# Hidden state written once and read by three taps: middle-tap weights in a tile of their own, vector work of the rows regrouped, and the idle products of TensorE counted row by row

## Chip, cores and metric

The kernel runs on the 8 cores of one Trainium2 chip. Each core works on 2 of the 16 images with all the weights. The metric is the device time of the slowest core in microseconds; each time below is a median of several executions, or a moment of one profiled execution.

## What is computed

One network of four stages per image (96 channels, 16x16 pixels): a row LSTM with a skip convolution, a group normalisation with a bilinear map, and twice an attention with a mixture of four experts. The change touches the first two stages and the weight preparation that is done beside them:

```python
def step(carry, h_row):
    _h, c = carry
    s = lax.conv_general_dilated(_h, w1, (1,), ((1, 1),), dimension_numbers=('NCW', 'OIW', 'NCW')) + h_row
    o, f, i, g = jnp.split(jax.nn.sigmoid(s), 4, axis=1)
    c = f * c + i * g
    _h = o * jnp.tanh(c)
    return ((_h, c), _h)
...
_, out_h = lax.scan(step, init, h_rows)
skip = lax.conv_general_dilated(out_h, w_skip * mask_skip, ...) + b_skip[None, :, None, None]
return x + skip
...
x = x + _L1_conv_ref(_gn(x), L1_conv_Vv, L1_conv_Vh)
t = _to_tokens(x)
t = t + _L2_attn_ref(_ln_t(t), ...)
```

`h_row` is the input convolution of the row, `w1` a convolution of width 3 over the hidden state of the row above (48 channels). `_L1_conv_ref` multiplies by two 16x16 matrices, each the product of 16 reflections.

## The kernel before

The program is written engine by engine, with semaphores; nothing is reordered by a scheduler. The order of each engine's instructions is the order in which its block issues them.

**The rows.** The loop over the 16 image rows, r = 0 to 15, is a recurrence. For row r TensorE adds the hidden products (`hidden_gates`, L540 to L554) to the input products that `input_gates` (L525) has put into PSUM one row earlier; gates G and F share one bank, I and O another. ScalarE applies the sigmoid to G and F together (`zero_gf`, L358), then to I (L362) and O (L364). VectorE multiplies forget gate and cell (`kept`, L1071), makes the new cell with a scan (L1074), ScalarE takes its tanh (L366), and VectorE multiplies it by the output gate, into `hid`. `hid` has 112 partitions: 0 to 47 hold the hidden row at columns 1 to 16 (L1086, semaphore `hid_first`), and 64 to 111 hold it again one column to the left (L1088, semaphore `hid_done`). With that second copy one product covers two taps of the convolution: `ws[:, 0]` holds the weights of tap 0 in its lower and of tap 1 in its upper partitions, `ws[:, 1]` those of tap 2, with zeros above. A row's hidden products are thus 2 for each gate, 8 in all; the profile shows each fp32 product as two instructions.

**Beside the rows.** TensorE also issues the skip products (`skip`, groups of rows in `SKIP_ROWS`), the transposes of the image, `select_rows` and `map_sums` for the reflections, half of the map's products (`mix`), and at each row's end products of a tile of zeros that nobody reads (`keep_warm`, L515): 4 of them up to row 9 and 3 after it, 11 and two short ones ahead of row 0's gates, 3 between these and row 1's input gates and 3 behind those. VectorE has, before `kept`, the work of `beside_gates(r)` (L1021): the reflections (`REFL_PLAN`, 2 or 3 in a row of rows 3 to 9), the adding of the skips, the low halves of the split weights (`low_part`, L994), the rounding and splitting of the experts' second bias (`round_b2` L1012, `split_b2` L1017), `spatial_map` (L998), `separate_sums` and the first `image_stats`. ScalarE rounds the high halves of the weights after the tanh (L352), and copies `refl_rows` (row 11, L374) and the first transposed image (row 10, L344).

**After the rows.** VectorE ends the statistics, adds the last skip (L980), takes group means by way of TensorE (L1104 to L1111), makes `centred` and `mixed`, and begins the token statistics `norm_stats(0, b)` (L1129). The attention of layer 0 follows.

**Loads.** SP issues all weights in one queue: the first and second part of `lstm_w`, `const`, then `att_w` and `ffn_w` of each layer.

Of the kernel before, what the change touches and what calls it, by code (L numbers as in the profile page):

```python
# [6 lines left out]
F32 = mybir.dt.float32  # L7
# [9 lines left out]
T = H * W  # L17
# [24 lines left out]
SKIP_ROWS = ((0, 4), (4, 8), (8, 11), (11, 15), (15, 16))  # L42
STAT_ROWS = ((0, 11), (11, 15), (15, 16))
# [28 lines left out]
def build(nc, x_d, lstm_d, const_d, vecs_d, att_d, ffn_d, out_d):  # L72
    ctx = ExitStack()
    with ctx:
# [13 lines left out]
        lstm_w = sb("lstm_w", [GM, LSTM_N])  # L88
        const = sb("const", [128, CONST_N])
# [3 lines left out]
        def part(blob, at, name, rows=slice(None)):  # L93
# [9 lines left out]
        ws = part(lstm_w, LSTM_AT, "ws").rearrange("p (t q m) -> p t q m", t=2, q=NGATE)  # L103
        wskip = part(lstm_w, LSTM_AT, "wskip")
# [87 lines left out]
        lstm_first, lstm_loaded, x_loaded, const_loaded, vec_loaded = (sem(n) for n in (  # L192
            "lstm_first", "lstm_loaded", "x_loaded", "const_loaded", "vec_loaded"))
# [3 lines left out]
        gf_mm, i_mm, o_mm, gf_done, i_done, o_done, kept_done, cell_done, tanh_done, hid_first, hid_done = (sem(n) for n in (  # L197
            "gf_mm", "i_mm", "o_mm", "gf_done", "i_done", "o_done", "kept_done", "cell_done", "tanh_done", "hid_first", "hid_done"))
# [31 lines left out]
        REFL_PLAN = (None, None, None, (0, 3), (3, 6), (6, 8), (8, 10), (10, 12), (12, 14), (14, 16)) + (None,) * 6  # L230
# [10 lines left out]
        def gf_bank(r): return 2 * (r % 2)  # L241
# [90 lines left out]
        def _(act):  # L332
# [22 lines left out]
            for r in range(H):  # L355
# [20 lines left out]
                if r == 10:  # L376
                    copy_image(0)
# [131 lines left out]
        def _(pe):  # L509
# [30 lines left out]
            def hidden_gates(r):  # L540


                for pair in ((G, F), (I, O)):
                    if G in pair:
                        pe.wait_ge(hid_first, r)
                        pe.wait_ge(hid_done, r)
                    for q in pair:
                        mm(gate_out(r, q), ws[:, 1, q, :], hid[:, r, :, 2:W + 2], start=False, stop=False,  # L548
                           skip_group_check=True)
                    for q in pair:  # L550
                        last = mm(gate_out(r, q), ws[:, 0, q, :], hid[:, r, :, 0:W], start=False, stop=True,  # L551
                                  skip_group_check=True)
                        if q != G:
                            last.then_inc((gf_mm, gf_mm, i_mm, o_mm)[q], 1)  # L554

            def skip(g):

                r0, r1 = SKIP_ROWS[g]
                pe.wait_ge(hid_first, r1)
# [11 lines left out]
            def mix(k, b, at=0, n=T):  # L571
# [4 lines left out]
                if k == 0 and b == 0:  # L576
                    pe.wait_ge(ones_copied, 1)
                last = mm(bank[MIX_BANK[b]][0:C, at:at + n], image_T[:, k, b, :], spatial[:, k, at:at + n],
                          start=k == 0 and at == 0, stop=k == TB - 1, skip_group_check=True)
# [23 lines left out]
            keep_warm(7, 11)  # L603
# [3 lines left out]
            keep_warm(7, 3)  # L607
            input_gates(1)
            keep_warm(7, 3)
            pe.wait_ge(hid_zeroed, HID_ZEROS)  # L610
            pe.wait_ge(lstm_loaded, 16)
            for r in range(1, H):
# [7 lines left out]
                if r == 9:  # L620
                    pe.wait_ge(skip_add, 2)
                    pe.wait_ge(const_loaded, 16)
                    transpose_image(0)
                if r == 10:

                    pe.wait_ge(refl_step, REFL_STEPS)
                    select_rows(0)
                    select_rows(1)
                if r == 11:
                    select_rows(2)  # L630
                if r == 12:
# [5 lines left out]
                if r < 10:  # L637
                    keep_warm(7, 4)
                elif r < 15:
                    keep_warm(5, 3)  # L640
                else:
                    keep_warm(gf_bank(14), 3)
# [306 lines left out]
        def _(dve):  # L949
# [71 lines left out]
            def beside_gates(r):  # L1021
# [16 lines left out]
                for g in range(len(SKIP_ROWS) - 2):  # L1038
                    if SKIP_ROWS[g][1] == r - 1:
                        add_skip(g)  # L1040
                if r == 10:
                    low_part(0, 0, 0)
                    dve.wait_ge(setup, SETUP_N)
                    copy(ones_r[:], ones_r[:].bitcast(F32)).then_inc(b2_done, 1)
                    dve.wait_ge(const_loaded, 16)
                    round_b2(0)
                if r == 11:
                    low_part(0, 0, 1)
                    low_part(0, 1, 0)
# [3 lines left out]
                if r == 13:  # L1053
                    low_part(0, 1, 1)
                    separate_sums()
                if r == 15:
                    low_part(0, 1, 2)
                    split_b2(1)
                if r == 14:
                    dve.wait_ge(skip_add, 3)  # L1060
                    image_stats(0, 0)
                    image_stats(0, 1).then_inc(gn_part, 1)
                    round_b2(1)
                    split_b2(0)
# [387 lines left out]
```

## Time and profile before

| | us |
|---|---|
| median of 3 runs (lowest to highest) | 153.85 (153.37 to 153.88) |
| profiled execution, its own time | 153.77 |
| its span on the slowest core, core 3 | 152.0 |
| spans of the 8 cores | 150.6 to 152.0 |
| TensorE busy in that span | 142.6 (94%) |
| VectorE, ScalarE, GpSimd busy | 92.9, 82.3, 19.9 |
| idle products (L515, 113 of them) | 36.5 |

The span runs from the first to the last instruction of a core; the execution's own time is 1.8 us more. The rows fill the time from 6.6 to 43.9 us on core 3, the group normalisation that to 48.2 us, the token statistics that to 51 us. Row 1's hidden products start at 9.65 us on core 3 and at 8.43 us on core 4, whose span is 150.6 us. SP issues the second part of `lstm_w` at 1.18 us and `const` at 1.64 us.

TensorE counts as busy while it multiplies zeros, so its share says nothing of what bounds the rows. What does is the order of events within a row: which of the two things TensorE waits for before a row's first hidden product comes last, the last idle product ahead of it in its own queue or the vector engine's write of `hid`.

### The profile page before, as it was taken

Reading aid. Unit: us, or ns where it says so; the run is one execution under the profiler, and the core shown is the slowest. Engines: PE = TensorE matmul, PEld = TensorE weight load, DVE = VectorE, ACT = ScalarE, POOL = GpSimd, SP = SyncE. Lnnn points to the kernel's source line nnn. Section 1 sums busy time; section 2 is a strip of 40 time slices with the busy share of each in tenths; the row PEclk is TensorE's granted clock in tenths of the full one; section 3 lists DMA queues with packets and bytes.
Section 4 is the critical chain, followed back from the end, with each engine's and each line's share of the span. In section 5 each row is a group of like instructions: output and inputs, shape, how many; then the busy total and the mean of one; then the engine's idle time right before and its main releaser. Section 6 shows DMA issues by size and latency. Waiting matters only on the chain.

```text
span 152.0 us, 3843 instructions; the slowest of 8 cores (150.6 to 152.0 us)
## 1 busy us (share of the span) xinstructions
PE 142.6 (94%) x1509; PEld 117.9 (78%) x1509; DVE 92.9 (61%) x366; ACT 82.3 (54%) x225; POOL 19.9 (13%) x40
## 2 busy tenths in 40 slices
PE   6999899999789799999999999999999899999991
PEld 5667567778466478876789999988677678999990
DVE  3147887877778769743238857796277413853711
ACT  3033556675477375747545545856662754564541
POOL 7612000000001300001040141000000104014000
PEclk9999999999999999999999999999999999999998
DMA  5999950000000000000000000000000000000001
GB/s 142 204 299 306 335 192 0 6 0 4 0 4 2 0 0 0 4 0 4 0 0 0 4 0 2 0 4 2 0 0 4 0 0 0 4 0 0 4 0 52
DMA packets 1377, 6.01 MB, mean 40 GB/s; under 512 B 176, under 2 KB 400, under 8 KB 1104
## 3 DMA queue, kind: packets, MB, share of 16 engines
q1 hardware_dynamic: 1200, 5.54, 12.2%
q10 hardware_dynamic: 160, 0.23, 0.7%
q8 instruction: 12, 0.20, 0.5%
q14 instruction: 5, 0.04, 0.1%
HBM read 5.57 MB, written 0.20 MB: 38 GB/s over the span
## 4 chain that ended last, share of the span: by engine, by line
PE 73%; DVE 16%; ACT 5%; issue 3%; POOL 0%; DVEq 0%
PE psum L832 13%; PE psum L515 13%; PE psum L813 5%; PE psum L767 4%; PE psum L817 4%; PE psum L814 4%; DVE i_cell L1074 2%; PE psum L742 2%; PE psum L676 2%; PE psum L680 2%; PE psum L758 2%; ACT cell_tanh L366 2%; PE psum L706 2%; PE psum L751 2%; DVE i_kept L1071 2%
## 5 line engine op out<-in xcount | busy, mean ns | idle before, releaser
L515 PE MATMUL psum<-idle 128*128 128x512 f32 (+1 forms) x113 | 36.5, 446 | 1.2 <-DVE idle L954 1.2
L448 ACT ACTIVATE act_h<-psum,ffn_w 128x256 f32<-128x256 f32 x48 | 22.5, 473 | 18.1 <-PE psum L817 18.1
L832 PE MATMUL psum<-ffn_w,act_h 128*128 128x96 f32 x192 | 27.9, 271 | 0.0
L832 PEld LDWEIGHTS psum<-ffn_w,act_h 128*128 128x128 f32 x192 | 25.0, 191 | 0.1
L515 PEld LDWEIGHTS psum<-idle 128*128 128x128 f32 x113 | 20.7, 205 | 5.0 <-DVE idle L954 1.2
L813 PE MATMUL psum<-xh,w_high 128*128 128x256 f32 x48 | 17.3, 361 | 0.2
L817 PE MATMUL psum<-xl,w_high 128*128 128x256 f32 x48 | 13.8, 288 | 0.0
L310 POOL TENSOR_TENSOR ln_rstd<-ln_var,half_neg 128x2 f32<-128x2 f32 x8 | 5.6, 698 | 61.1 <-DVE ln_var L1136 61.0
L814 PE MATMUL psum<-xh,w_low 128*128 128x256 f32 x48 | 13.5, 280 | 0.0
L416 ACT ACTIVATE neg_high<-psum,const 112x256 fp32r<-112x256 f32 x24 | 9.8, 472 | 4.9 <-PE psum L680 4.8
L431 ACT ACTIVATE probs_T<-psum 128x384 f32<-128x384 f32 x24 | 10.1, 492 | 3.9 <-PE psum L758 3.9
L1159 DVE TENSOR_REDUCE blk_max<-psum 128x6 f32<-128x768 f32 x12 | 11.3, 953 | 1.2 <-PE psum L715 1.0
L548 PEld LDWEIGHTS psum<-hid,lstm_w 112*48 112x48 f32 x120 | 5.6, 123 | 8.0 <-DVE hid L1086 6.9
L1240 DVE SCALAR_TENSOR_TENSOR tok<-psum,gate,tok 128x96 f32<-128x96 f32 x28 | 7.6, 313 | 5.7 <-PE psum L832 5.4
L1152 DVE TENSOR_TENSOR qk_split<-psum,neg_high 112x512 fp32r<-112x512 f32 x12 | 8.3, 690 | 4.2 <-ACT neg_high L416 4.0
L358 ACT ACTIVATE zero_gf<-psum 112x32 f32<-112x32 f32 x16 | 3.2, 199 | 13.4 <-PE psum L551 9.3
L813 PEld LDWEIGHTS psum<-xh,w_high 128*128 128x128 f32 x48 | 9.2, 191 | 1.5 <-issue 1.4
L817 PEld LDWEIGHTS psum<-xl,w_high 128*128 128x128 f32 x48 | 9.0, 188 | 0.3
L814 PEld LDWEIGHTS psum<-xh,w_low 128*128 128x128 f32 x48 | 9.2, 191 | 0.0
L316 POOL TENSOR_TENSOR g_exp<-euler,g_diff 128x8 f32<-128x8 f32 x4 | 6.5, 1636 | 19.3 <-DVE g_diff L1203 19.3
L548 PE MATMUL psum<-hid,lstm_w 112*48 112x32 f32 x120 | 6.9, 212 | 2.2 <-DVE hid L1088 2.0
L366 ACT ACTIVATE cell_tanh<-i_cell 48x32 f32<-48x32 f32 x16 | 3.6, 227 | 7.5 <-DVE i_cell L1074 7.5
(177 smaller groups left out, 308.6 us busy)
## 6 DMA issues: line engine op xcount, KB each, us to landing
ffn_w<-in_ffn SPq DMA_DIRECT2D x2, 1544.0 KB, 16.4
att_w<-in_att SPq DMA_DIRECT2D x2, 432.0 KB, 11.9
const<-in_const SPq DMA_DIRECT2D x1, 761.5 KB, 8.4
lstm_w<-in_lstm SPq DMA_DIRECT2D x1, 252.4 KB, 6.9
lstm_w<-in_lstm SPq DMA_DIRECT2D x1, 252.0 KB, 3.8
image<-in_x ACTq DMA_DIRECT2D x1, 192.0 KB, 4.0
out<-out_sb SPq DMA_DIRECT2D x2, 96.0 KB, 1.7
vecs<-in_vecs ACTq DMA_DIRECT2D x1, 34.0 KB, 6.7
```

The costliest lines, as they stand in the source:

```text
L416: last = nc.scalar.activation(neg_high[:, b, j % 2, a, :], own_bank(b, QK[j])[0:GM, a * T:(a + 1) * T], ACT.Copy, scale=neg)
L431: nc.scalar.activation(probs_T[:, b, h, :], own_bank(b, SCORES[h // 2][h % 2])[:, 0:3 * HALF], ACT.Exp, scale=QK_SCALE[l]).then_inc(exp_do ...
L448: nc.scalar.activation(act_h[:, b, i % 3, :], own_bank(b, HIDDEN[i % 2])[:, 0:T], ACT.Gelu, bias=part(ffn_w[l], FFN_AT, "b1")[:, i:i + 1]) ...
L515: mm(bank[at][:, 0:n], idle[:, 0:HALF], idle[:, 0:n], start=True, stop=True)
L548: mm(gate_out(r, q), ws[:, 1, q, :], hid[:, r, :, 2:W + 2], start=False, stop=False, skip_group_check=True)
L813: mm(out, w1_high[l][:, w], xh[:, cols], start=True, stop=False)
L814: mm(out, w1_low[l][:, w], xh[:, cols], start=False, stop=False)
L817: mm(out, w1_high[l][:, w], xl[:, cols], start=False, stop=True).then_inc(h_mm[b], 1)
L832: last = mm(out[:, t, :], act_h[:, b, i % 3, t * HALF:(t + 1) * HALF], part(ffn_w[l], FFN_AT, "w2")[:, i * C:(i + 1) * C], start=False, st ...
L1152: tt(qk_split[:, b, j, :, :].rearrange("p a t -> p (a t)"), own_bank(b, QK[j])[0:GM, :], neg_high[:, b, j % 2, :, :].rearrange("p a t -> p ...
L1159: nc.vector.tensor_reduce(blk_max[:, b, 2 * j:2 * j + 2, :], pair, AX.X, ALU.max).then_inc(s_max[b], 1)
L1240: last = stt((last_tok if final else tok)[:, at, :], out[:, t, :], gate_scalar[:, at, e, :], tok[:, at, :], ALU.mult, ALU.add)
```

## The change

- `hid` is written once a row (L1088 and `hid_first` are gone). The upper partitions stay zero. Three taps of products read it, `taps[0]`, `taps[1]` and `taps[2]`, each over 112 partitions: 3 products for each gate, 12 a row.
- The middle tap has a tile `ws_mid`, loaded by two more transfers of SP between `lstm_w` and `const` (48 and 64 partitions, 768 bytes each); TensorE waits for them before row 1.
- Idle products: 9 in place of 11 at the start, then 5 and 2 in place of 3 and 3; rows 1 to 7 have 3, and rows 8 to 15 have 2, 3, 3, 1, 1, 2, 2, 3.
- Skips in 4 groups of 8, 4, 3 and 1 rows; VectorE adds the first two in rows 11 and 13. The statistics are cut at rows 12 and 15.
- Reflections: 2 in each of rows 3 to 10. `select_rows` is in row 11, `transpose_image(0)` in row 12, its copy on ScalarE in row 12, and `mix(0, 1)` and `mix(0, 0)` are whole (256 columns), in rows 13 and 14.
- `low_part(0, 0, 0)` moves from row 10 to row 14. Pieces 0, 1 and 2 of `low_part(0, 1, .)` move behind the rows: ahead of the last skip's add, behind `bn_aggr`, and ahead of the token statistics. Both `round_b2` go behind `gn_square`, both `split_b2` ahead of the first `normalise_heads` of the attention.

```diff
-SKIP_ROWS = ((0, 4), (4, 8), (8, 11), (11, 15), (15, 16))
-STAT_ROWS = ((0, 11), (11, 15), (15, 16))
+SKIP_ROWS = ((0, 8), (8, 12), (12, 15), (15, 16))
+ADD_ROWS = (11, 13)
+STAT_ROWS = ((0, 12), (12, 15), (15, 16))
...
+        ws_mid = sb("ws_mid", [GM, NGATE, FEAT])
...
+        taps = (ws[:, 0, :, :], ws_mid[:], ws[:, 1, :, :])
...
-        REFL_PLAN = (None, None, None, (0, 3), (3, 6), (6, 8), (8, 10), (10, 12), (12, 14), (14, 16)) + (None,) * 6
+        IDLE_ROWS = (0,) + (3,) * 7 + (2, 3, 3, 1, 1, 2, 2, 3)
+        REFL_PLAN = (None,) * 3 + tuple((j, j + 2) for j in range(0, H, 2)) + (None,) * 5
...
+            first, end = LSTM_AT["ws"]
+            middle = (first + end) // 2
+
+            for rows, source in ((slice(0, FEAT), lstm_d[G1:GM, first:middle]), (slice(FEAT, GM), lstm_d[FEAT:GM, middle:end])):
+                sp.dma_start(ws_mid[rows, :, :].rearrange("p q m -> p (q m)"), source).then_inc(ws_loaded, 16)
...
-                if r == 10:
+                if r == 12:
                     copy_image(0)
...
                     if G in pair:
-                        pe.wait_ge(hid_first, r)
                         pe.wait_ge(hid_done, r)
-                    for q in pair:
-                        mm(gate_out(r, q), ws[:, 1, q, :], hid[:, r, :, 2:W + 2], start=False, stop=False,
-                           skip_group_check=True)
-                    for q in pair:
-                        last = mm(gate_out(r, q), ws[:, 0, q, :], hid[:, r, :, 0:W], start=False, stop=True,
-                                  skip_group_check=True)
-                        if q != G:
-                            last.then_inc((gf_mm, gf_mm, i_mm, o_mm)[q], 1)
+                    for tap in range(3):
+                        for q in pair:
+                            last = mm(gate_out(r, q), taps[tap][:, q, :], hid[:, r, :, tap:tap + W], start=False, stop=tap == 2,
+                                      skip_group_check=True)
+                            if tap == 2 and q != G:
+                                last.then_inc((gf_mm, gf_mm, i_mm, o_mm)[q], 1)
...
-            keep_warm(7, 11)
+            keep_warm(7, 9)
...
-            keep_warm(7, 3)
+            keep_warm(7, 5)
             input_gates(1)
-            keep_warm(7, 3)
+            keep_warm(7, 2)
...
+            pe.wait_ge(ws_loaded, 16 * 2)
...
-                if r in (12, 13):
-                    mix(0, 1, (r - 12) * HALF, HALF)
-                if r in (14, 15):
-                    mix(0, 0, (r - 14) * HALF, HALF)
...
+                if r in (13, 14):
+                    mix(0, 14 - r)
+                keep_warm(7 if r < 11 else 5 if r == 11 else 4 if r < 15 else gf_bank(14), IDLE_ROWS[r])
...
-                tt(hid[0:FEAT, r + 1, :, 1:W + 1], o, c_tanh, ALU.mult).then_inc(hid_first, 1)
-                if r + 1 < H:
-                    tt(hid[G1:GM, r + 1, :, 0:W], o, c_tanh, ALU.mult).then_inc(hid_done, 1)
+                tt(hid[0:FEAT, r + 1, :, 1:W + 1], o, c_tanh, ALU.mult).then_inc(hid_done, 1)
...
+            low_part(0, 1, 0)
             add_skip(len(SKIP_ROWS) - 1)
...
+            low_part(0, 1, 1)
             dve.wait_ge(gn_mm, 1)
...
+            round_b2(0)
+            round_b2(1)
             dve.wait_ge(gn_mm, 2)
...
+            low_part(0, 1, 2)
             for b in range(B):
                 dve.wait_ge(mix_tr, b + 1)
                 norm_stats(0, b)
...
+                    split_b2(0)
+                    split_b2(1)
                     normalise_heads(l, 0)
```

TensorE's queue for one plain row (row 6 is one), before. `48x32` is the output of a gate product, `x2` the two gates of a pair:

```order
L548 MATMUL psum<-hid,lstm_w 48x32 x2
L551 MATMUL psum<-hid,lstm_w 48x32 x2
L548 MATMUL psum<-hid,lstm_w 48x32 x2
L551 MATMUL psum<-hid,lstm_w 48x32 x2
L532 MATMUL psum<-image,lstm_w 48x32 x2
L534 MATMUL psum<-image,lstm_w 48x2x15 x2
L532 MATMUL psum<-image,lstm_w 48x32 x2
L534 MATMUL psum<-image,lstm_w 48x2x15 x2
L515 MATMUL psum<-idle 128x512 x4
```

The same row after the change (its line numbers are those of the changed kernel):

```order
L557 MATMUL psum<-hid,lstm_w 48x32 x2
L557 MATMUL psum<-hid,ws_mid 48x32 x2
L557 MATMUL psum<-hid,lstm_w 48x32 x4
L557 MATMUL psum<-hid,ws_mid 48x32 x2
L557 MATMUL psum<-hid,lstm_w 48x32 x2
L541 MATMUL psum<-image,lstm_w 48x32 x2
L543 MATMUL psum<-image,lstm_w 48x2x15 x2
L541 MATMUL psum<-image,lstm_w 48x32 x2
L543 MATMUL psum<-image,lstm_w 48x2x15 x2
L524 MATMUL psum<-idle 128x512 x3
```

Four gate products are added, two of them ahead of the G and F gates' completion, and one idle product is gone.

VectorE's queue behind the last row, before (`gn_stats` to `ln_st` is the group normalisation and the first token statistics):

```order
L985 BN_STATS gn_stats<-image 96x6 x2
L980 SCALAR_TENSOR_TENSOR image<-psum,lstm_w,image 96x2x16
L985 BN_STATS gn_stats<-image 96x6 x2
L1101 BN_AGGR gn_mv<-gn_stats 96x2 x2
L1104 TENSOR_TENSOR gn_dev<-gn_mv,psum 96x2
L1105 TENSOR_SCALAR gn_neg_mean<-psum 96x2
L1108 SCALAR_TENSOR_TENSOR gn_square<-gn_dev,gn_mv 96x1 x2
L1111 TENSOR_SCALAR gn_var<-psum 96x2
L1116 SCALAR_TENSOR_TENSOR centred<-mix_ones,gn_neg_mean,psum 96x256 x2
L1121 SCALAR_TENSOR_TENSOR mixed<-centred,gn_rstd,image 96x256 x2
L1129 BN_STATS ln_st<-psum 128x6 x2
```

And after:

```order
L982 BN_STATS gn_stats<-image 96x6 x2
L991 TENSOR_TENSOR w_low<-ffn_w,w_high 128x256
L977 SCALAR_TENSOR_TENSOR image<-psum,lstm_w,image 96x2x16
L982 BN_STATS gn_stats<-image 96x6 x2
L1087 BN_AGGR gn_mv<-gn_stats 96x2 x2
L991 TENSOR_TENSOR w_low<-ffn_w,w_high 128x256
L1091 TENSOR_TENSOR gn_dev<-gn_mv,psum 96x2
L1092 TENSOR_SCALAR gn_neg_mean<-psum 96x2
L1095 SCALAR_TENSOR_TENSOR gn_square<-gn_dev,gn_mv 96x1 x2
L1009 CAST b_high<-ffn_w 2x384 x2
L1100 TENSOR_SCALAR gn_var<-psum 96x2
```

The queue goes on with `centred`, `mixed`, one more `w_low` of 512 columns, and `ln_st`. Three `w_low` and two `b_high` instructions now stand in front of instructions that the group normalisation needs.

## Rows read from the trace of the kernel before

The rows are of core 3, the slowest.

**Rows 1.** Timeline, image row 6 (start, us, engine, line, operation, count).

```profile
20.90 0.28 PE L548 MATMUL psum<-hid,lstm_w 112*48 112x32 f32 x4 [0.21 <-DVE hid L1088]
...
20.98 0.29 PE L551 MATMUL psum<-hid,lstm_w 112*48 112x32 f32 x4
...
21.54 0.19 DVE L1071 TENSOR_TENSOR i_kept<-zero_gf,i_cell 48x32 f32<-48x32 f32 x1
...
21.74 1.19 PE L515 MATMUL psum<-idle 128*128 128x512 f32 x4
21.84 0.28 DVE L1074 TENSOR_TENSOR_SCAN i_cell<-zero_gf,i_kept 48x64 f32<-48x64 f32 x1
...
22.41 0.19 DVE L1086 TENSOR_TENSOR hid<-out_gate,cell_tanh 48x32 f32<-48x32 f32 x1
22.63 0.19 DVE L1088 TENSOR_TENSOR hid<-out_gate,cell_tanh 48x32 f32<-48x32 f32 x1
...
22.97 0.28 PE L548 MATMUL psum<-hid,lstm_w 112*48 112x32 f32 x4
```

**Rows 2.** Timeline of DVE, `kept` of rows 1 and 15 (16 such rows).

```profile
10.30 0.19 DVE L1071 TENSOR_TENSOR i_kept<-zero_gf,i_cell 48x32 f32<-48x32 f32 x1 [1.22 <-ACT zero_gf L358]
...
42.69 0.19 DVE L1071 TENSOR_TENSOR i_kept<-zero_gf,i_cell 48x32 f32<-48x32 f32 x1
```

**Rows 3.** Timeline of PE, row 8's skip product to row 9's start.

```profile
25.87 0.46 PE L562 MATMUL psum<-hid,lstm_w 112*96 112x128 f32 x2
26.09 1.18 PE L515 MATMUL psum<-idle 128*128 128x512 f32 x4
27.20 0.28 PE L548 MATMUL psum<-hid,lstm_w 112*48 112x32 f32 x4
```

**Rows 4.** Timeline, the copies and the map of rows 11 and 12.

```profile
31.76 0.33 ACT L344 ACTIVATE image_T<-psum 128x192 f32<-128x192 f32 x1
...
32.45 0.19 DVE L1071 TENSOR_TENSOR i_kept<-zero_gf,i_cell 48x32 f32<-48x32 f32 x1
...
33.97 0.21 ACT L374 ACTIVATE refl_rows<-psum 128x48 f32<-128x48 f32 x1
...
35.00 0.19 DVE L1071 TENSOR_TENSOR i_kept<-zero_gf,i_cell 48x32 f32<-48x32 f32 x1
```

**Rows 5.** Timeline of DVE from the last skip to the first token statistics.

```profile
44.31 0.25 DVE L980 SCALAR_TENSOR_TENSOR image<-psum,lstm_w,image 96x32 f32<-96x32 f32 x1
...
45.62 0.15 DVE L1104 TENSOR_TENSOR gn_dev<-gn_mv,psum 96x2 f32<-96x2 f32 x1 [0.42 <-PE psum L649]
...
46.65 0.16 DVE L1111 TENSOR_SCALAR gn_var<-psum 96x2 f32<-96x2 f32 x1 [0.42 <-PE psum L653]
...
47.70 0.88 DVE L1121 SCALAR_TENSOR_TENSOR mixed<-centred,gn_rstd,image 96x256 f32<-96x256 f32 x2
48.66 0.43 DVE L1129 BATCH_NORM_STATS2 ln_st<-psum 128x6 f32<-128x96 f32 x2
```

**Rows 6.** Groups by tile (ns min/median/max): low halves, `b2` work, `mixed`.

```profile
L994 DVE TENSOR_TENSOR w_low<-ffn_w,w_high x8: 416/554/693, 32.0 to 101.9; 128x256 fp32r<-128x256 f32 x4, 128x512 fp32r<-128x512 f32 x2, 128x516 fp32r<-128x516 f32 x2
L1012 DVE CAST b_high<-ffn_w x2: 332/336/341, 30.0 to 39.1; 2x384 fp32r<-2x384 f32 x2
L1017 DVE SCALAR_TENSOR_TENSOR b_split<-b_high,const,ffn_w x2: 600/603/606, 39.5 to 42.1; 2x384 fp32r<-2x384 f32 x2
...
L1121 DVE SCALAR_TENSOR_TENSOR mixed<-centred,gn_rstd,image x2: 477/480/482, 47.7 to 48.1; 96x256 f32<-96x256 f32 x2
```

**Rows 7.** Timeline of DVE, the wait in the first attention.

```profile
67.61 0.23 DVE L1172 RECIPROCAL den<-psum 128x12 f32<-128x12 f32 x1 [1.65 <-PE psum L777]
```

**Rows 8.** DMA issues (KB each, us to landing).

```profile
const<-in_const SPq DMA_DIRECT2D x1, 761.5 KB, 8.4
lstm_w<-in_lstm SPq DMA_DIRECT2D x1, 252.4 KB, 6.9
```

**Rows 9.** Windows: row 14, core 3 (length, busy by engine, PEclk).

```profile
38.71:41.53 2.82, 2.00 (x37) 1.51 (x37) 2.30 (x9) 0.86 (x5) 0.00 (x0) 1.00 0.00 0
```

More of the change, by code:

```diff
@@ L189, in build @@
         gate = sb("gate", [128, TILES, NE])
-        lstm_first, lstm_loaded, x_loaded, const_loaded, vec_loaded = (sem(n) for n in (
-            "lstm_first", "lstm_loaded", "x_loaded", "const_loaded", "vec_loaded"))
+        lstm_first, lstm_loaded, ws_loaded, x_loaded, const_loaded, vec_loaded = (sem(n) for n in (
+            "lstm_first", "lstm_loaded", "ws_loaded", "x_loaded", "const_loaded", "vec_loaded"))
         att_loaded = [sem(f"att_loaded{l}") for l in range(LAYERS)]
@@ L196, in build @@
         hid_zeroed, idle_set, masked_w, setup = (sem(n) for n in ("hid_zeroed", "idle_set", "masked_w", "setup"))
-        gf_mm, i_mm, o_mm, gf_done, i_done, o_done, kept_done, cell_done, tanh_done, hid_first, hid_done = (sem(n) for n in (
-            "gf_mm", "i_mm", "o_mm", "gf_done", "i_done", "o_done", "kept_done", "cell_done", "tanh_done", "hid_first", "hid_done"))
+        gf_mm, i_mm, o_mm, gf_done, i_done, o_done, kept_done, cell_done, tanh_done, hid_done = (sem(n) for n in (
+            "gf_mm", "i_mm", "o_mm", "gf_done", "i_done", "o_done", "kept_done", "cell_done", "tanh_done", "hid_done"))
         skip_mm, skip_add = sem("skip_mm"), sem("skip_add")
@@ L569, in transpose_image, with mix @@
                 last.then_inc(img_tr, 1)
-            def mix(k, b, at=0, n=T):
+            def mix(k, b):
                 pe.wait_ge(img_copied, k + 1)
@@ L577, in mix @@
                     pe.wait_ge(ones_copied, 1)
-                last = mm(bank[MIX_BANK[b]][0:C, at:at + n], image_T[:, k, b, :], spatial[:, k, at:at + n],
-                          start=k == 0 and at == 0, stop=k == TB - 1, skip_group_check=True)
+                last = mm(bank[MIX_BANK[b]][0:C, 0:T], image_T[:, k, b, :], spatial[:, k, :],
+                          start=k == 0, stop=k == TB - 1, skip_group_check=True)
                 if k == TB - 1:
@@ L619, in _ @@
                         skip(g)
-                if r == 9:
-                    pe.wait_ge(skip_add, 2)
+                if r == 11:
+                    pe.wait_ge(refl_step, REFL_STEPS)
                     pe.wait_ge(const_loaded, 16)
+                    for k in range(3):
+                        select_rows(k)
+                if r == 12:
+                    pe.wait_ge(skip_add, 1)
                     transpose_image(0)
[L624 to L631, printed above, removed]
-                    map_sums()
-                if r in (12, 13):
-                    mix(0, 1, (r - 12) * HALF, HALF)
-                if r in (14, 15):
-                    mix(0, 0, (r - 14) * HALF, HALF)
[L637 to L642, printed above, removed]
+                    map_sums()
+                if r in (13, 14):
+                    mix(0, 14 - r)
+                keep_warm(7 if r < 11 else 5 if r == 11 else 4 if r < 15 else gf_bank(14), IDLE_ROWS[r])
             skip(len(SKIP_ROWS) - 1)
@@ L1036, in beside_gates @@
                     reflect_dot(end - 1)
[L1038 to L1046, printed above, removed]
+                if r in ADD_ROWS:
+                    add_skip(ADD_ROWS.index(r))
                 if r == 11:
                     low_part(0, 0, 1)
-                    low_part(0, 1, 0)
                 if r == 12:
@@ L1053, in beside_gates @@
                 if r == 13:
-                    low_part(0, 1, 1)
                     separate_sums()
+                if r == 14:
+                    low_part(0, 0, 0)
+                    dve.wait_ge(setup, SETUP_N)
+                    copy(ones_r[:], ones_r[:].bitcast(F32)).then_inc(b2_done, 1)
                 if r == 15:
[L1057 to L1060, printed above, removed]
+                    dve.wait_ge(skip_add, 2)
                     image_stats(0, 0)
                     image_stats(0, 1).then_inc(gn_part, 1)
-                    round_b2(1)
-                    split_b2(0)
             dve.wait_ge(hid_zeroed, HID_ZEROS)
```

2 lines of the change are left out of this document (1 added, 1 removed).

## The prediction, made before the changed kernel ran

> **What bounds the kernel now.** I read the timeline of the image rows first. In a plain row, row 6 [rows 1], the first hidden product starts at 20.90 us and row 7's at 22.97: a step of 2.07 us. The reader is to see two chains that end together. One goes through the other engines: 0.64 us from the start to `kept` (21.54), 0.30 to the scan (21.84), 0.57 to the first write of `hid` (22.41), 0.22 to the second (22.63), which ends at 22.82, and 0.15 on to row 7's product; together 2.07. The other is TensorE's own queue: 16 gate products take 0.84 (to 21.74), four idle products 1.19, to 22.93. Taking away only one of the two gives little, and the change touches both.
>
> Then I read `kept` over all rows: 10.30 in row 1 and 42.69 in row 15 [rows 2], 32.39 us for 14 steps, where 14 plain ones would be 28.98. The difference of 3.4 us is in rows with more work beside the gates. Last comes the stretch behind the rows [rows 5], where VectorE waits only in small gaps.
>
> **A plain row after.** Removed: the second write, 0.22. Added on that chain: two gate products ahead of G's and F's completion. A group of two starts 0.08 to 0.09 after the one before it (20.90, 20.98) [rows 1]; so +0.09. The chain becomes 2.07 - 0.22 + 0.09 = 1.94. I's and O's products end 0.18 later against their old place and O's sigmoid 0.09 later against the tanh, which had room. TensorE's queue: four more products, two groups of 0.09, so 0.84 + 0.18 = 1.02 up to the idle ones; three of these take 1.19 less one product of 512 columns, which is 0.21 at the full granted clock (2.4 GHz) [rows 9], so 0.98. That makes 2.00 if the last one has to end; but where the queue was the later chain, row 9's first product started at 27.20 although four idle products from 26.09 ended at 27.27 [rows 3], 0.07 ahead. So 1.93. I take 1.94, and 2.00 as the upper end.
>
> Here a page speaks against the change. [Rows 1] have the four instructions of a group in 0.09, 0.022 each. The Trainium skill, "TensorE: Matmul & The Clock Gate", Part 1, names a floor of about 25 ns start to start, but about 62 ns for each matmul where its sequencer's microcode decodes them. By the second figure the four added instructions would cost 0.25 on the chain (an estimate from that page), more than the write gives. The trace agrees with the first.
>
> **The other rows.** In steps from `kept` to `kept`:
> - Rows 1 to 8, seven plain steps: 7 x 1.94 = 13.58.
> - Row 8 to 9: the skip has 256 columns. With 128 it holds the queue for 0.22 (25.87 to 26.09) [rows 3], so now 0.43, with two idle products: 1.02 + 0.43 + 0.77 - 0.07 = 2.15.
> - Rows 9 to 11: 3.88. VectorE's two reflections in rows 3 to 10 now fit ahead of `kept`, as the two in row 6 did [rows 1]; three did not. In row 11 the large add and a low half of 0.42 [rows 6] just fit.
> - Row 11 to 12: 2.55, as now (32.45 to 35.00) [rows 4]. `spatial_map` waits for ScalarE's copy of `refl_rows` (33.97), which follows the tanh and a rounding, and the write of `hid` has no part in that. No gain.
> - Row 12 to 13: ScalarE gets the image copy, 0.33 [rows 4], behind a rounding; by 1.94 plus what sticks out, 0.17: 2.11.
> - Row 13 to 14: a low half of 0.69 [rows 6] and the cast of `ones_r` about fill the room, and TensorE's queue (map product of 256 columns, 0.43, two idle) is level: 1.97.
> - Row 14 to 15: TensorE's queue bounds, with the same content: 2.15.
>
> Sum 28.39 against 32.39: **4.0 us less**. Nearly half comes from the plain part of each step, the rest from work that leaves these rows: `b2` and the low halves of `w1`, 0.34 + 0.34 + 2 x 0.60 + 2 x 0.42 + 0.69 [rows 6], 3.4 us in all.
>
> **What the moved work costs later.** Five instructions go into the group normalisation [rows 5]. The first low half, 0.42, stands ahead of the last skip's add (44.31), where no idle is shown: +0.42. The second, 0.42, meets a wait of 0.42 ahead of `gn_dev`: 0. Two `round_b2` of 0.34 meet a wait of 0.42 ahead of `gn_var`: +0.26. The low half of 0.69 comes between `mixed`, which ends at 48.58, and `ln_st` at 48.66: +0.61. That is 1.29 if nothing overlaps. But successors begin a little before their predecessor's end: two `mixed` of 0.48 [rows 6] take 0.88 together [rows 5], 0.08 less than their sum. Each of the five has such a seam, 0.4 in all. I take **+0.9**; the ends are 0.5, with a seam on both sides of each, and 1.3. Both `split_b2`, 1.2 us, go into a wait of 1.65 ahead of `den` [rows 7]: nothing, with 0.45 to spare; that cover is TensorE's, and if it went they would cost what sticks out.
>
> **The start.** Ahead of row 1 there is one idle product less, and two fewer ahead of row 0, which lets row 0's chain begin earlier. Row 1's first hidden product is 0.64 ahead of `kept`, at 9.66 [rows 1, 2]; one product is 0.21 at 2.4 GHz, 0.43 at 1.2, so -0.3, and +0.09 for its two new gate products: **-0.2**. Upper end: `ws_mid` is issued ahead of `const`, which lands at 1.64 + 8.4 = 10.04 us, and behind the second part of `lstm_w`, at 1.18 + 6.9 = 8.08 [rows 8]. If it came with `const`, row 1 would start 0.4 later than now, +0.5 with the gates. I take it near the first, as 86 KB are little beside 762 KB. Lower end -0.5. The later weights move back by as much; each is first read rows after it lands, so nothing.
>
> Sum: -4.0 + 0.9 - 0.2 = **-3.3 us**. The profiled execution took 153.77, 0.08 below the median of 153.85, so about 150.5 is forecast.
>
> **Rivals.**
> 1. *TensorE's queue becomes the bound.* Then each of the ten plain steps is 2.00 or a little more, and the queue-bound ones grow likewise: 13 x 0.08 = 1.0 more, and 0.3 of filler at its upper end: 151.8. For it: both chains are level in [rows 1]. Against it: the 0.07 of [rows 3].
> 2. *The clock falls, and the kernel is slower.* Rows 11 and 12 have one idle product each in about 4.5 us, where every row had three or more. The granted clock was 1.00 in row 14 with TensorE busy 2.00 of 2.82 us [rows 9], the emptiest row now. If it fell to 1.2 GHz there, rows 12 to 14 would pay: the 1.02 of gates, the map product and the idle ones double, less the part that others hide; row 13's queue of 2.15 would become about 3.7, the same for row 14, and row 12 about +1.1: 1.5 + 1.5 + 1.1 = 4.1, then 0.3 in what follows. Time 153.77 - 3.3 + 4.4 = 154.9. It decides once the low clock lasts longer than two rows. Against it: gate products are a quarter more, and they follow one another without a gap for 1.02 of each row.
>    The Trainium skill, same page, Part 1, says that an idle array is put back to 1.2 GHz and that activity releases it. No row here shows such a fall.
> 3. *The work only moves.* The filler costs all of its 1.3, the weights come late (+0.5), plain steps are 2.02, and rows 12 to 15 keep their length: -4.0 + 1.1 + 1.0 + 1.3 + 0.5 = -0.1. Time 153.7, no change. Against it: several upper ends at once.
>
> **Chances.** Forecast 0.68, with its own range of 149.5 to 151.3; rival 1 0.16; rival 2 0.08; rival 3 and what lies about it 0.08. The likeliest gives the time, 150.5. The range takes the forecast's lower end (start -0.5 and filler 0.5 make 149.8, 0.3 more for rows that gain more) and reaches up over rival 1: 149.4 to 152.3. A measurement can tell about 0.5% here, 0.77 us. Faster by more than that: the forecast, rival 1 and a part of rival 3, 0.87. Slower: rival 2's part beyond 154.6, 0.07. Between: 0.06.
>
> **What would show it.** Right: plain steps of 1.93 to 1.95 between `kept` rows; 28.4 us from `kept` of row 1 to that of row 15; the step from row 11 to 12 still 2.55; from the last `hid` to `ln_st` 0.9 us more than now; `den` still with a wait ahead of it; row 1 at 9.3 to 9.5 us on a core whose clock rises late. Wrong: hidden products that start right behind idle ones with steps of 2.0; a PEclk below 1.00 behind row 11; an `ln_st` that waits for something other than VectorE; row 1 released by a DMA.

## The result: 7% slower, and the profile after

| | before | after |
|---|---|---|
| median of 4 runs, us | 153.87 (153.37 to 154.04) | 164.75 (163.97 to 165.28) |
| ratio, 95% interval | | 1.0712 (1.0649 to 1.0775) |
| the profiled execution; span of its slowest core | 153.77; 152.0 | 164.96; 163.2 |
| TensorE matmuls | 1509 | 1606 |

The prediction, 150.5 us with a range to 152.3, was wrong. The spans and granted clocks of the cores in the profile after:

```profile
core 0: 149.8 us, clock 1.000
core 1: 150.6 us, clock 1.000
core 2: 163.2 us, clock 0.906
core 3: 150.3 us, clock 0.999
...
core 5: 162.1 us, clock 0.905
core 6: 149.3 us, clock 0.998
```

The forecast of 150.5 us for the execution means 148.7 for the slowest core's span, as the two differ by 1.8. Six cores take 149.3 to 150.6 us; two are 12 us longer, at a mean clock of 0.905. In each of the four executions two or three cores are like that (0.895 to 0.916, 160.8 to 163.5 us), and which ones changes. The kernel before has single cores with a lower clock too (0.954 and 0.957), but in only 2 of its 57 executions on record (160.24 and 160.80 us). Windows of core 2 (length, busy by engine, PEclk, DMA share, GB/s):

```profile
16.00:20.00 4.00, 3.17 (x62) 2.21 (x60) 2.41 (x15) 1.88 (x8) 0.00 (x0) 1.00 0.98 318
22.00:24.00 2.00, 0.90 (x39) 0.79 (x35) 1.54 (x10) 1.53 (x6) 0.00 (x0) 1.00 0.10 35
24.00:28.00 4.00, 3.61 (x48) 2.62 (x48) 1.69 (x12) 1.49 (x6) 0.00 (x0) 0.82 0.02 4
28.00:52.00 24.00, 24.00 (x299) 19.02 (x298) 9.49 (x39) 9.06 (x35) 0.00 (x0) 0.50 0.01 2
52.00:60.00 8.00, 7.99 (x31) 5.90 (x31) 5.75 (x24) 4.70 (x18) 0.72 (x1) 0.67 0.00 0
```

The clock falls to 0.50 (1.2 GHz) in row 8, at 26.5 us, and stays there until 57.3 us, through all image rows left and most of the group normalisation, although TensorE is shown busy for 24.00 of 24.00 us. Behind the fall a row takes 3.3 us instead of 1.9. What came ahead of it stands in TensorE's timeline of core 2:

```profile
16.01 0.26 PE L543 MATMUL psum<-image,lstm_w 96*48 96x30 f32 x4
17.10 0.96 PE L524 MATMUL psum<-idle 128*128 128x512 f32 x3 [0.83 <-issue]
...
22.65 0.25 PE L543 MATMUL psum<-image,lstm_w 96*48 96x30 f32 x3
24.39 0.23 PE L543 MATMUL psum<-image,lstm_w 96*48 96x30 f32 x1 [1.49 <-issue]
24.55 0.96 PE L524 MATMUL psum<-idle 128*128 128x512 f32 x3
```

and in that of core 5, where the idle products of row 5 already lengthen:

```profile
17.28 0.96 PE L524 MATMUL psum<-idle 128*128 128x512 f32 x3 [1.30 <-issue]
...
19.19 1.49 PE L524 MATMUL psum<-idle 128*128 128x512 f32 x3
20.61 0.38 PE L557 MATMUL psum<-hid,lstm_w 112*48 112x32 f32 x4
...
23.93 0.38 PE L557 MATMUL psum<-hid,lstm_w 112*48 112x32 f32 x4
```

TensorE stands still at two places, and "issue" says that it waits for nothing the profile shows: idle products depend on nothing. Core 2's clock falls 2.1 us after the end of its second stop, core 5's (at 19.4 us) 2.1 us after the end of its only one. Every core has at least one of these two stops, of 0.4 to 1.6 us; the kernel before has none that "issue" ends in its rows. Counting all of TensorE's records (matmuls, weight loads and its own waits for semaphores), it goes on with its 444th and its 700th instruction, 256 apart, on every core. Part 3 of the page has the other half:

```profile
q8 instruction: 12, 0.20, 0.5%
```

12 packets, 0.20 MB: 16 KB each. Put beside the instructions, from the trace's DMA records (us from the start of the span):

```
kernel, core     instr. 188   packet under way    443rd     444th
before, 0          11.01       15.57 to 17.09     18.30     18.49
after, 0           10.32       14.46 to 16.48     15.82     17.58
after, 2           10.17       14.35 to 15.59     16.06     17.10
after, 5            9.87       14.77 to 15.87     15.77     17.28
                 instr. 444                       699th     700th
before, 0          18.49       21.22 to 22.69     25.87     26.10
after, 2           17.10       21.98 to 22.91     22.69     24.39
                 instr. 700                       955th     956th
after, 2           24.39       25.54 to 26.62     33.10     33.11
```

Where TensorE had to wait, it goes on 1.1 to 1.6 us after such a packet has landed. A packet starts after TensorE has entered the block ahead of the one it carries: 1.2 us later in the last line, where the DMA engines are free, and 4 to 5 us later in the changed kernel while the weights are under way (DMA share 0.98 until 20 us). That is some 7 us (6.2 to 7.7 over the cores) from entering a block to having the next. The kernel before took 7.3 us over its 256 instructions (11.01 to 18.30), so it was just in time: two of its cores have a gap of 0.2 to 0.3 us at the 444th, the others none. The changed one, with 86 matmuls and loads in a row for 72 and rows of 1.91, takes 5.5 to 5.9. The Trainium skill, "Runtime: NRT & Kernel Launch", section "Instruction fetch mechanics", has the blocks of 256 instructions and calls a crossing mostly hidden. The blocks agree with the trace; the stops here are not hidden.

On the cores that kept their clock the forecast terms can be read. A plain row, core 0:

```profile
20.39 0.28 PE L557 MATMUL psum<-hid,lstm_w 112*48 112x32 f32 x4
...
21.13 0.19 DVE L1058 TENSOR_TENSOR i_kept<-zero_gf,i_cell 48x32 f32<-48x32 f32 x1 [0.19 <-ACT zero_gf L367]
...
21.41 0.96 PE L524 MATMUL psum<-idle 128*128 128x512 f32 x3
...
22.00 0.19 DVE L1073 TENSOR_TENSOR hid<-out_gate,cell_tanh 48x32 f32<-48x32 f32 x1
...
22.30 0.28 PE L557 MATMUL psum<-hid,lstm_w 112*48 112x32 f32 x4
```

The step is 1.91, for 2.07 in [rows 1]. The stretch behind the rows, and `den`, on the same core:

```profile
41.05 0.19 DVE L1073 TENSOR_TENSOR hid<-out_gate,cell_tanh 48x32 f32<-48x32 f32 x1
...
43.14 0.15 DVE L1091 TENSOR_TENSOR gn_dev<-gn_mv,psum 96x2 f32<-96x2 f32 x1
...
44.20 0.14 DVE L1100 TENSOR_SCALAR gn_var<-psum 96x2 f32<-96x2 f32 x1
...
46.63 0.42 DVE L1118 BATCH_NORM_STATS2 ln_st<-psum 128x6 f32<-128x96 f32 x2
...
65.57 0.23 DVE L1161 RECIPROCAL den<-psum 128x12 f32<-128x12 f32 x1 [0.60 <-PE psum L774]
```

Both waits of 0.42 in [rows 5] are filled, and 0.60 of the 1.65 in [rows 7] is left.

### The profile page after: what moved, and what is told of

It is laid out like the page before. It is cut to its first block, busy times and chain, and to the rows that moved or that the text cites. A ratio compares the mean times of both kernels' runs of the same rounds, so it can differ in the third digit from the quotient of the medians.

```text
span 163.2 us, 4005 instructions; the slowest of 8 cores (149.3 to 163.2 us)
## 1 busy us (share of the span) xinstructions
PE 153.2 (94%) x1606; PEld 127.0 (78%) x1606; DVE 90.3 (55%) x350; ACT 82.9 (51%) x225; POOL 19.9 (12%) x40
## 4 chain that ended last, share of the span: by engine, by line
PE 85%; DVE 4%; DMA 3%; issue 3%; ACT 2%; POOL 1%; DVEq 0%; POOLq 0%
PE psum L524 15%; PE psum L829 12%; PE psum L557 8%; PE psum L810 5%; PE psum L764 4%; PE psum L814 4%; PE psum L811 3%; DMA image<-in_x 3%; PE psum L541 2%; PE psum L543 2%; PE psum L739 2%; PE psum L673 2%; PE psum L584 2%; PE psum L755 2%; PE psum L677 2%
## 5 line engine op out<-in xcount | busy, mean ns | idle before, releaser
L524 PE MATMUL psum<-idle 128*128 128x512 f32 (+1 forms) x96 | 38.4, 519 | 2.0 <-DVE idle L951 1.2
L829 PE MATMUL psum<-ffn_w,act_h 128*128 128x96 f32 x192 | 27.9, 271 | 0.0
L557 PEld LDWEIGHTS psum<-hid,lstm_w 112*48 112x48 f32 x240 | 11.7, 155 | 7.4 <-issue 5.2
L557 PE MATMUL psum<-hid,lstm_w 112*48 112x32 f32 x240 | 14.1, 239 | 0.3 <-DVE hid L1073 0.3
L1058 DVE TENSOR_TENSOR i_kept<-zero_gf,i_cell 48x32 f32<-48x32 f32 x16 | 3.0, 188 | 15.2 <-ACT zero_gf L367 15.0
L543 PE MATMUL psum<-image,lstm_w 96*48 96x30 f32 x128 | 8.7, 230 | 1.5 <-issue 1.5
```

Source lines behind the costliest of these rows:

```text
L524: mm(bank[at][:, 0:n], idle[:, 0:HALF], idle[:, 0:n], start=True, stop=True)
L543: last = mm(gate_out(r, q)[:, :, 1:W], wi[:, 0, q, :], x[:, :, 0:W - 1], start=False, stop=False, skip_group_check=True)
L557: last = mm(gate_out(r, q), taps[tap][:, q, :], hid[:, r, :, tap:tap + W], start=False, stop=tap == 2, skip_group_check=True)
L829: last = mm(out[:, t, :], act_h[:, b, i % 3, t * HALF:(t + 1) * HALF], part(ffn_w[l], FFN_AT, "w2")[:, i * C:(i + 1) * C], start=False, st ...
```

## Experiments

**Which of the change's parts drops the clock?** Theory A: TensorE's late instructions make the stop, and the stop drops the clock. B: three idle products in a row are too few by themselves. C: the third tap does it. The first four kernels:

```
e1:  IDLE_ROWS = (0,) + (4,) * 7 + (3, 4, 4, 2, 2, 3, 3, 4)
e2:  kernel before, with the changed IDLE_ROWS and 9, 5, 2 ahead of row 1
e3:  changed kernel;     if l: sp.wait_ge(hid_done, 6)      ahead of layer 1's loads
e4:  e3, and             sp.wait_ge(hid_done, 2)            ahead of ffn_w[0]
```

> The changed kernel with one idle product more in each row (four in rows 1 to 7, as the kernel before has). In the profile of the changed kernel TensorE stands still twice on most cores, for 0.8 to 1.6 us, at its 443rd and at its 699th instruction (256 apart), and resumes about 1.4 us after a 16 KB packet of the instruction queue has landed; two cores fall to a granted clock of 0.50 behind such a stop and end 12 us later. Theory A (late instructions make the stop, and the stop drops the clock): the stops stay, as a row still has more TensorE instructions than before, but are shorter by what two and a half rows gained, 0.21 us each per row, so 0.3 to 1.0 us; the clock falls on fewer cores or on none; 152 to 153 us if on none, 163 or more if still on one. Theory B (three idle products in a row are too few, stop or no stop): full clock on all cores, 152 us, stops unchanged. Theory C (the third tap's products drop the clock): still 164 us.

Measured 154.18, 1.0011 (0.9993 to 1.0029): as the kernel before. No core falls in the trace, and one of 80 over all ten executions does; the stops are 0.3 to 0.7 us. A plain row is 2.15, since TensorE's queue bounds it. So the kernel with the fourth idle product keeps the clock, and the product costs what the rows gained. A and B both allow this.

> The kernel before with nothing of the change but its numbers of idle products: 9, 5 and 2 ahead of row 1 for 11, 3 and 3, then 3 in a row for 4, one or two in rows 11 to 14. Theory A: TensorE has fewer instructions in a row than the kernel before (two fewer per row), so its 443rd is reached when the instructions are there or nearly; no stop above 0.4 us, granted clock 1.00 on all cores, 153 to 154 us. Theory B: two or more cores at 0.90, 162 to 166 us. Theory C: as A.

Measured 163.27, 1.0631 (1.0580 to 1.0682), with rows as long as before. My expectation from A was wrong: without the tap, too, one core falls for long in each of four executions. But in the trace it is the core with the longest stop (core 2; core 0 stopped at the same instruction for 1.24 us and did not fall there, the others for less than 0.3):

```profile
18.01 0.29 PE L535 MATMUL psum<-image,lstm_w 96*48 96x30 f32 x4
21.18 0.24 PE L533 MATMUL psum<-image,lstm_w 96*48 96x32 f32 x3 [2.89 <-issue]
```

and its window behind that:

```profile
22.00:52.00 30.00, 30.00 (x350) 22.95 (x350) 17.21 (x75) 13.10 (x49) 0.00 (x0) 0.51 0.01 3
```

Its packet was under way from 18.71 to 19.62 us, 8 us after TensorE had entered the block ahead (10.73). C is out, as there is no third tap here. Three other cores, core 0 among them, fell at 35 to 36 us, for 3 to 10 us, with no such stop ahead, behind TensorE's sparse rows 11 and 12: rival 2's place.

> The changed kernel, but SyncE waits for the hid of row 5 before it issues layer 1's two weight loads (1.98 of the 5.5 MB); they land some 8 us later than now and are first read in rows 9 and 11. Theory A: the stop at the 443rd instruction stays as it is (0.8 to 1.6 us), since the loads of layer 0 still run when that packet is asked for; the stop at the 699th goes, as its packet then finds free DMA engines. The clock falls on one or two cores in some of the executions: 150 us in the best, 162 to 165 in the others. Theory D (TensorE's instructions come late whatever else the DMA engines do): both stops stay, 164 to 165 us. Theory B or C: 164 to 165 us, whatever the stops.

> The changed kernel, but SyncE waits for the hid of row 1 before layer 0's ffn weights and for that of row 5 before layer 1's loads. About 2 MB are then under way ahead of row 1, and the packet with the 443rd instruction should start within 1 us of being asked for, where it now starts 4.3 us after the 187th instruction. Theory A: no stop of TensorE in rows 1 to 8, granted clock 1.00 on all cores, row steps of 1.91 to 1.94 us; the undisturbed cores' 149.3 to 150.6 us lose 2 us of stops: 148.5 to 150 us in all. Theory D: stops as now, 164 us. Theory B or C: no stop, but two or more cores at a clock of 0.90, 162 to 164 us. A late weight load would show as a wait of ScalarE in row 6 (up to 1 us more).

Measured 160.36 and 160.18 (the latter 1.0451, 1.0402 to 1.0500). The stops did not go but moved with the loads. In e3, where layer 0's loads are as before, the stop at the 444th stays (up to 0.9 us) and that at the 700th is gone; in its place seven cores stop at the 956th, for 0.85 to 1.93 us, and five of them fall at 31.5 to 32.5 us. In e4 the first packet starts 0.7 us after the block ahead is entered (core 3), for 4.2, and there is no stop at the 444th or 700th instruction; the held loads end at 27 to 30 us, the packet of the 956th starts only at 24.6 to 27.2, and TensorE stops there (core 3):

```profile
27.47 0.26 PE L545 MATMUL psum<-image,lstm_w 96*48 96x32 f32 x4
29.67 0.28 PE L547 MATMUL psum<-image,lstm_w 96*48 96x30 f32 x4 [1.93 <-issue]
```

The clocks of e4 fall at 30 to 32 us instead of 19.4 and 26.5, on four cores with stops of 1.33 to 1.93 and not on those with 0.46, 0.62 and 1.04 (nor on one with 1.49). Theory D (the instructions are late whatever else the DMA engines do) is out: in these runs they are late only where weights are under way.

**Removing the stops, and making them by hand.**

```
e5: ffn_w[0] behind row 1, att_w[1] behind row 4, ffn_w[1] in quarters behind rows 5, 6, 8, 9
e9: the same with the quarters behind rows 5, 6, 7, 8
e6: e5, and in rows 4 and 7 ahead of hid:  nc.vector.memset(act_h[..., 0:1280], 0.0)
e7: e2 with e5's loads      e8: kernel before with e5's loads
```

> The changed kernel with its late weights in small portions: layer 0's ffn weights wait for the hid of row 1, layer 1's att weights for that of row 4, and layer 1's ffn weights go in four quarters of 386 KB behind the hid of rows 5, 6, 8 and 9. In the run with both holds the first two stops were gone, but layer 1's 1.98 MB, issued at once behind row 5, were under way when the packet with TensorE's 955th instruction was asked for, it started only at 25 to 27 us, TensorE stopped for 0.5 to 1.9 us at 27 to 28 us, and four cores fell to a clock of 0.50 from 30 to 32 us on; the cores without a fall ended at 147.8 to 149.2 us. Theory A (a late packet makes the stop, the stop drops the clock): no packet waits more than 2 us, no stop over 0.4 us in rows 1 to 11, clock 1.00, about 147.7 us by core and 149.5 us in all. Theory B (three idle products in a row are too few by themselves): no stop, but several cores still at a clock of 0.93 to 0.96, 158 us or more.

Measured 152.59, 0.9875 (0.9837 to 0.9913). Seven cores without a stop of 0.4 us or more keep the clock. Core 5 stops for 1.05 us and falls from 35.2 to 38.6 us. This stop is not a late packet, as my next expectation has it: the packet that starts at 30.65 us has landed at 31.59. It is the last quarter of the weights themselves, which landed at 31.15; ScalarE waited for it ahead of its rounding, and so the next row's `hid` was late:

```profile
31.17 0.63 ACT L370 ACTIVATE w_high<-ffn_w 128x512 fp32r<-128x512 f32 x1 [1.22 <-DMA ffn_w<-in_ffn]
...
33.97 0.28 PE L566 MATMUL psum<-hid,lstm_w 112*48 112x32 f32 x4 [1.05 <-DVE hid L1082]
```

> The kernel with the weights in portions took 152.6 us, 0.9875 of the kernel before; in its profile seven cores kept a full clock and took 146.7 to 148.7 us, and the eighth stopped for 1.05 us at 33 us, behind a packet that started at 30.6 us when the last weights had landed, and fell to 0.50 for 3.4 us. Here the four quarters of layer 1's ffn weights go behind the hid of rows 5, 6, 7 and 8, and so end some 2 us earlier. Theory A: that packet no longer waits, no stop over 0.4 us in rows 1 to 14, clock 1.00 on all cores in nearly all executions, 150.3 to 151.0 us (0.977 to 0.981 of before). Rival: the quarters now crowd the packet asked for at 21.5 us, which starts at 24 to 25 us instead of 22 to 24, and the stop moves to 27 us: 152 to 156 us. If falls in rows 12 and 13 come from their few idle products alone, as in the kernel before with the changed numbers, they stay: 152.5 us.

Measured **150.04, 0.9765 (0.9728 to 0.9802)**. TensorE has no stop over 0.4 us in the rows and ScalarE no wait for a load. The cores of the trace, of an execution of 151.71 us (core 3's clock rose only at 10.7 us, so its row 1 began 2 us later than on the others):

```profile
core 0: 147.6 us, clock 1.000
...
core 2: 146.9 us, clock 1.000
core 3: 149.9 us, clock 1.000
core 4: 147.0 us, clock 1.000
```

Core 2's window over rows 1 to 9:

```profile
10.00:28.00 18.00, 17.66 (x397) 13.50 (x396) 13.54 (x78) 11.27 (x43) 0.86 (x2) 1.00 0.68 206
```

TensorE is busy for 17.66 of 18.00 us. Against the changed kernel nothing differs but when three loads are issued and that one goes in quarters, and the median is 14.7 us lower. With three idle products in a row and no stop the clock stays, so theory B is out.

> The kernel with the weights in portions, and a pause put in by hand: VectorE clears 1280 columns of act_h (a tile not yet in use; an estimate of 1.2 us from the 0.57 us of 612 columns of hid) ahead of hid in rows 4 and 7, so TensorE stands still for some 1.2 us there twice, with its instructions at hand. Theory A: the pause does what the late packets did; one or more cores fall to 0.50 behind it, 160 to 165 us. Theory B' (late packets and the falling clock share a cause, but a pause alone does nothing): clock 1.00 and 2.4 us more than without the pauses, 152 us.

Measured 166.35 (156.57 to 166.60): a pause of 1.18 us with the instructions at hand does the same. In four of five executions one to three cores fall for long (0.884 to 0.916), in the fifth two for less (0.956). Core 7, behind its second pause (23.84 to 25.0 us):

```profile
22.00:26.00 4.00, 2.83 (x83) 2.29 (x81) 3.11 (x14) 2.00 (x9) 0.00 (x0) 1.00 0.60 162
26.00:52.00 26.00, 26.00 (x308) 20.38 (x303) 11.19 (x48) 10.54 (x39) 0.00 (x0) 0.50 0.11 32
```

> The kernel before with the changed numbers of idle products (163.3 us on its own; one core stopped for 2.9 us at 18.3 us and fell at 22.4, three others fell at 35 to 36 us, in rows 11 and 12, for 3 to 10 us) and the weights in portions. Theory A: no stop, so no core falls at 20 to 25 us; the falls in rows 11 and 12 stay, as nothing there changes: 153 to 156 us. Theory B: still one core or more at 0.90, 161 to 164 us.

Measured 156.09, 1.0128 (1.0073 to 1.0184). No core falls at 20 us in the trace, six at 35 to 38 us for 7 to 10 us. One execution of four, 163.3, does have a long fall (0.894 on one core), for which there is no trace; its cause is open.

> The kernel before with the weights in portions and nothing else. It reaches its 443rd TensorE instruction at 18.3 us, within 0.1 us of when its packet is ready, and its 699th later than that. Theory A: nothing to gain, 153.5 to 154.2 us, and fewer executions that have a core with a falling clock (one in 13 of the kernel before). Theory E (the DMA traffic slows the rows in other ways, by contention): 1 us or more faster, also in the row steps of 2.07.

Measured 153.70, 0.9978 (0.9960 to 0.9997): within what I called no change. The load order is worth nothing to the kernel before.

**Does a pause alone suffice, and what is the third tap worth?**

```
e10: kernel before with e6's pauses        e12: e9 with e1's IDLE_ROWS and e6's pauses
e11: e9 with the second write of hid and two taps
```

> The kernel before (four idle products in a row), with the pause by hand alone: VectorE clears 1280 columns of act_h ahead of hid in rows 4 and 7, so TensorE stands still for 1.2 us there twice. Put into the changed kernel with its weights in portions, it dropped the clock on one to four cores in each of five executions and cost up to 16 us. Theory A1 (a pause of TensorE is enough): one or more cores fall, 160 us or more in most executions. Theory A2 (it takes the pause together with the changed kernel's three idle products in a row): clock 1.00, 153.9 us and 2 x 1.2 less what the rows have to spare, 156 us.

Measured 156.58, 1.0173 (1.0135 to 1.0212): no core falls in the trace, and none in the four executions is below 0.967. Core 2's first pause:

```profile
19.79 0.28 PE L548 MATMUL psum<-hid,lstm_w 112*48 112x32 f32 x4 [1.53 <-DVE hid L1090]
```

and the window over it:

```profile
18.00:22.00 4.00, 2.32 (x38) 1.50 (x36) 3.48 (x15) 1.20 (x5) 0.00 (x0) 1.00 0.76 272
```

> The kernel with the weights in early portions (150.0 us), with four idle products in a row for three, and the pause by hand of 1.2 us ahead of hid in rows 4 and 7. With three idle products the same pause dropped the clock on up to four cores and cost up to 16 us; in the kernel before, with four, every core kept it and the two pauses cost 2.7 us. Theory A2 (a standstill of some 1.2 us drops the clock only where a row has no more than three idle products): full clock on all cores; row steps of 2.15, where TensorE's queue bounds (1.02 of gates, 1.19 of idle products, 0.07 of overlap), so about ten times 0.23, 2.3 us, and 2.4 for the pauses: 154.5 to 155.5 us. Theory A3 (the three-tap row, not the number of idle products, makes the pause harmful): one or more cores fall, 163 us or more in most executions.

Measured 155.09, 1.0075 (1.0044 to 1.0106), a full clock through the rows on every core in the trace, rows of 2.15. The pause left TensorE idle for only 0.95, as the extra product fills a part, so this is the weaker test; with e10's 1.53 it speaks for A2. Only the number of idle products, not a mechanism behind it, is tested by these two.

> The kernel with the weights in portions (quarters behind rows 5 to 8), but the hidden state written twice and multiplied with two taps as in the kernel before; the idle products and the moved work stay as changed. By the working of the forecast a plain row is 2.07 us for 1.91 to 1.94, as the second write (0.22) comes back and two products of 0.09 go; ten rows of 0.14, so 1.4 to 1.6 us more than with three taps, 151.7 to 152.6 us. Rival: the third tap gives nothing by itself, the moved work alone shortens the rows: 150.3 to 151.0 us. TensorE has less to do in such a row (2.0 of 2.07 busy for 1.9 of 1.9), so a fall of the clock on single cores would speak for a bound set by activity: 155 us or more.

Measured 164.29 (154.55 to 166.74). The loads were timed for the other program: TensorE enters its second block at 10.7 to 11.7 us here, 0.2 us behind the issue of `ffn_w[0]`, where in e9 it was 0.7 ahead of it, and three cores stop for 1.5 to 2.0 us at 18 us; two of them fall. Of the five cores without a stop three fall for 3.4 us in the attention, at 50 us; the two others take 149.1 and 149.4, for 146.9 to 148.3 on seven cores of e9. A plain row is 2.07 for 1.91, and rows 1 to 15 take 29.8 us for 28.3. So the tap is worth 0.16 in a plain row and 1.4 us over the rows, where its instructions are there in time.

## Why the prediction was wrong

**The step that failed.** I summed TensorE's queue from the durations of its products ("four more products, two groups of 0.09") and took their instructions as given. Seven more matmuls and seven more loads in each row of a shorter length ask for 256 instructions every 5.7 us, where the weights let them come about every 7. [Rows 8] showed loads of SyncE that take 7 to 8 us to land, and I used them for `ws_mid` alone. That is the missing term: 1.9 to 2.4 us of stops on the cores with a full clock, and behind the stops the clock.

**Rival 2 had the mechanism, with the wrong place, price and chance.** I had a falling clock in rows 11 and 12, for 4.4 us, at 0.08. It fell in rows 5 to 8. On core 2 the 14 steps took 41.5 us against 27.9 to 28.3 undisturbed: 2.3 of stops and 11 at 1.2 GHz, and 2.1 more in the group normalisation. Its place was possible: e2 and e7, the kernel before with the changed numbers of idle products, fall there. The changed kernel had no fall there in its trace, nor had e9; e5's fall at 35.2 us came behind its stop. I read "busy 2.00 of 2.82 us" in row 14 [rows 9] as margin; a margin has to cover the longest stop, not the mean row. The rule cited there from the Trainium skill, that an idle array is put back to 1.2 GHz, agrees with e6, where it fell behind a pause; by e10 a pause of 1.53 need not do it.

**The plain row**, forecast 1.94, is 1.91. The two chains were right: with four idle products 2.15 (e1), with the tap undone 2.07 (e11), with fewer idle products alone 2.07 (e2). Rival 1's steps of 2.00 or more did not come. Which chain ends last now is not shown: in the row above the first hidden product starts 0.11 us behind the end of `hid`, and 0.07 ahead of the end of the last idle product, as in [rows 3].

**The other rows.** The steps from row 8 on are 2.08, 3.86, 2.55, 2.02, 1.95, 2.06 on core 0, forecast 2.15, 3.88, 2.55, 2.11, 1.97, 2.15. Without stops rows 1 to 15 take 27.9 (e9, core 4) or 28.3 on the other cores, where row 2 is 0.4 longer; forecast 28.4, before 32.4. That the sum meets its forecast is in part luck: the 0.4 of row 2 was not foreseen, and the other steps were each up to 0.1 shorter than forecast.

**The moved work**, forecast +0.9, lower end 0.5: from the last `hid` to `ln_st` 5.58 us, before 4.99: +0.6. `den` still waits.

**The start**, forecast -0.2, upper end +0.5: the scan of row 1 starts at 10.16 us, before at 9.78 (medians of eight cores): +0.4. I counted one idle product less in all. But between row 0's gates and row 1's there are now seven for six, and row 1 is ready no sooner than these: the scan of row 0 comes 0.15 earlier, that of row 1 3.2 us behind it for 2.7.

Undisturbed these make -4.1 + 0.6 + 0.4 = -3.1, forecast -3.3. In e9 row 1's scan is only 0.1 late (9.90 us by the median core), which makes -3.4, and its median core is 3.3 shorter than that of the kernel before (147.8 for 151.1). The execution as a whole is 3.8 shorter; no run explains the remaining 0.5. The size of the sum held where the instructions arrive, but some of that is luck: the rows were off by 0.1, the moved work by 0.3 and the start by 0.6, and the last went the other way.

## What to carry to other kernels

Where large loads run beside a dense stretch of small instructions, look at the instruction packets too: take the time at which the engine enters each block of 256 instructions, add the time until the next packet has landed and is in use (some 7 us here), and see whether the engine gets to the end of its block first. If it does, issue the loads in portions, but early enough that no engine waits for a portion itself (e5), and time them anew for each program (e11). A standstill of a microsecond is cheap in itself, and can cost ten where the engine's clock has little margin; so give the margin by the longest stop of any core, not by the mean. Of eight cores the slowest counts: 9 falls on the 32 cores of four executions were paid in each of the four.

## What was not expected of the hardware

- A stop does not always drop the clock: of the cores of the changed kernel with a stop of 1.2 us or more, two fell (1.30 and 1.49) and five did not (1.21 to 1.57). In the traces of the changed kernel, e3 and e4 together, 11 of the 18 cores with a stop of 1.17 us or more fell, 0.7 to 3.0 us after its end, and none of the 6 without. What decides it among the 18 stays open.
- Once down in row 5 or 8 the clock stayed at 0.50 for some 31 us (core 5, core 2), with TensorE shown busy all the time. Falls that began later, at 30 to 38 us in e2 to e7, lasted 3 to 21 us.
- A packet of 16 KB waited 4 to 5 us as a rule while weights were under way, 6 to 7 on one core of e2 and three of e11, and once 8 (e2, core 2).
- Row 2's scan takes 0.75 us for 0.28 where GpSimd's product for `refl_vecs` (0.61) starts with it (after, core 1, 12.34 us). That is the 0.4 of row 2 above. Why the one slows the other was not tested.
